# Four groups of batches instead of three in a fused attention and mixture-of-experts kernel

**Profiler page.** How to read it: one execution, slowest core, us unless ns; L and a number is a source line. 1 busy time by engine, 2 the same in 40 slices (tenths; PEclk the granted TensorE clock), 3 DMA queues, 4 the chain that set the end, 5 groups by cost and what they waited for, 6 DMA issues and landing times.

```text
span 3466.2 us, 54495 instructions
## 1 busy us (share of the span) xinstructions
PE 2288.8 (66%) x17130; PEld 1509.4 (44%) x17130; DVE 1693.4 (49%) x3598; ACT 1310.2 (38%) x2581; POOL 1500.8 (43%) x1480
## 2 busy tenths in 40 slices
PE   4765665766666666656655597499877777777720
PEld 2333333333333333333323386399755455555510
DVE  4564554545445454444434254355555555555544
ACT  1432332333333232222323375377644444454410
POOL 0235454454545445444454403100255555555567
PEclk8887877877777776777776799699977778777855
DMA  3334343343424633333363365566655666665643
GB/s 125 112 115 152 99 152 116 125 136 130 156 81 149 208 105 129 116 114 101 121 233 105 107 211 184 196 220 217 217 189 188 196 195 204 199 206 194 201 128 111
DMA packets 320384, 541.06 MB, mean 156 GB/s; under 512 B 45473, under 2 KB 166721, under 8 KB 318529
## 3 DMA queue, kind: packets, MB, share of 16 engines
q1 hardware_dynamic: 240816, 357.94, 31.3%
q0 software_dynamic: 53760, 151.06, 13.2%
q10 hardware_dynamic: 25536, 28.58, 2.4%
HBM read 292.84 MB, written 269.75 MB: 162 GB/s over the span
## 4 chain that ended last, share of the span: by engine, by line
PE 37%; issue 18%; POOL 16%; DVE 9%; DMA 6%; another core or an unknown queue 5%; SPq 5%; ACT 3%; ACTq 1%; POOLq 0%; DVEq 0%
POOL x_sorted L693 6%; PE ps L952 5%; PE ps L933 4%; PE ps L934 4%; PE ps L935 4%; SPq L521 4%; DMA qk_parts<-pbuf 3%; DVE mn L1353 2%; PE ps L995 2%; PE ps L993 2%; PE ps L994 2%; PE ps L892 2%; POOL pbuf L659 2%; POOL qf L655 2%
## 5 line engine op out<-in xcount | busy, mean ns | idle before, releaser
L1077 ACT ACTIVATE pT<-ps 128x1024 f16<-128x1024 f16 (+4 forms) x1376 | 775.0, 587 | 1175.1 <-PE ps L871 676.9
L707 POOL DMA_INDIRECT ks<-y_sorted,idx x512 | 511.4, 999 | 484.4 <-DMA y_sorted<-work 291.3
L693 POOL DMA_INDIRECT x_sorted<-xhl,idx x512 | 508.3, 993 | 375.4 <-DVE idx L1408 226.4
L1353 DVE TENSOR_REDUCE mn<-ps 128x1 f32<-128x512 f32 (+3 forms) x704 | 425.0, 636 | 478.5 <-PE ps L849 300.8
L933 PE MATMUL ps<-pT,gu_hi 128*128 128x256 f16 x1408 | 416.6, 296 | 66.4 <-issue 48.0
L869 PE MATMUL ps<-qs,ks 99*128 99x512 bf16 (+3 forms) x1024 | 340.1, 353 | 166.0 <-DMA qs<-mrow 100.5
L934 PE MATMUL ps<-pT,gu_hi 128*128 128x256 f16 x1408 | 416.9, 296 | 39.1 <-issue 37.3
L935 PE MATMUL ps<-pT,gu_lo 128*128 128x256 f16 x1408 | 416.8, 296 | 29.7 <-issue 29.2
L847 PE MATMUL ps<-ks,qs 96*128 96x512 bf16 (+3 forms) x1024 | 313.1, 343 | 62.2 <-issue 23.6
L952 PE MATMUL ps<-identh,qs 128*128 128x128 f16 x2816 | 257.7, 233 | 101.6 <-issue 72.3
L1514 DVE TENSOR_TENSOR vx<-vx 128x512 f16<-128x512 f32 x176 | 121.9, 693 | 311.0 <-ACT vx L1077 254.4
(11 more groups left out here) (172 smaller groups left out, 3718.5 us busy)
## 6 DMA issues: line engine op xcount, KB each, us to landing
qs<-x_sorted SPq DMA_DIRECT2D x352, 256.0 KB
y_sorted<-work SPq DMA_DIRECT2D x352, 256.0 KB
x_sorted<-zeros_h SPq DMA_DIRECT2D x99, 256.0 KB
qk_parts<-pbuf SPq DMA_DIRECT2D x64, 384.0 KB
qs<-qk_parts SPq DMA_DIRECT2D x64, 384.0 KB
ks<-qk_parts SPq DMA_DIRECT2D x64, 384.0 KB
qk_parts<-pbuf SPq DMA_DIRECT2D x64, 256.0 KB
attention<-yev ACTq DMA_DIRECT2D x64, 256.0 KB
```

Source lines behind the costliest of these rows:

```text
L693: pool.indirect_dma_start(xsort[g][:, :], bass.IndirectOffsetOnAxis(ap=at, axis=0), xhl[:, t, :], None).then_inc(s_scat, 16)
L707: pool.indirect_dma_start(yg[:, n % NYG, :].bitcast(I32), None, ysort[g][:, :], bass.IndirectOffsetOnAxis(ap=at, axis=0)).then_inc(s_yg[n ...
L1077: return nc.scalar.activation(o, i, f, **k)
L1353: V.tensor_reduce(mn[:, tt, h0:h0 + nh], ps[:, odd_bank("max", b, g, m), 0:nh * n].rearrange("p (a n) -> p a n", a=nh), axis=AX.X, op=ALU. ...
```

**Starting point.**

| what | value |
|---|---|
| median of 3 runs | 3466.34 us (3445.78 to 3469.54) |
| the profiled execution | 3468.0 us |
| its span | 3466.2 us |
| mean granted TensorE clock | 0.781 of full speed |
| busy share TensorE, VectorE, ScalarE, GpSimd | 66%, 49%, 38%, 43% |
| HBM read and written | 292.84 and 269.75 MB |

**Reference program.**

```python
def reference(L0_attn_x, ...):                 # x: (16, 512, 256) float32
    x = L0_attn_x
    x = _layernorm(x + attention(x))           # 16 heads of 16, rotary, causal softmax, projection
    x = _layernorm(x + ffn(x))
    return x

def ffn(x):                                    # 8192 rows
    probs = softmax(x @ gate_w.T)              # 32 experts
    top_w, top_idx = top_k(probs, 8); top_w = top_w / sum(top_w)
    comb = sum(one_hot(top_idx, 32) * top_w[..., None], axis=1)
    for guw, dw, w_e in (gate_up_w, down_w, comb.T):     # expert dimension 128
        g, u = split(x @ guw.T, 2)
        acc = acc + ((u * silu(g)) @ dw.T) * w_e[:, None]
    return acc
```

**Patch.** The batches are split into four groups of 5, 4, 4 and 3. The groups have 56, 48, 48 and 40 slots, 192 in all. The sums of the first three groups run in steps 60 to 106, 108 to 154 and 156 to 194 (160, 128 and 128 gathers), where before they ran in steps 84 to 138 and 140 to 178 (256 and 160). The sums of the last three batches stand behind the last slot in both. There is one more table and one more round of clearing (32 stores of 256 KB).

From step `COMBINE[0][0] - LAG` on, the copy of a slot's second block of results is made by ScalarE instead of VectorE (`y_on_vector`, a function of the same constant): from slot 58, before from slot 82.

```diff
-GROUPS = ((0, 8), (8, 13), (13, 16))
+GROUPS = ((0, 5), (5, 9), (9, 13), (13, 16))
 NG = len(GROUPS)
 ...
-COMBINE = ((SLOT0[1] + 4, SLOT0[2] + 2), (SLOT0[2] + 4, SLOT0[3] + 2), (SLOT0[3] + 4, SLOT0[3] + 16))
+COMBINE = [(SLOT0[g + 1] + 4, SLOT0[g + 2] + 2) for g in range(NG - 1)] + [(S + 4, S + 16)]
```

**Effect.** New time over old: 1.0207, so slower.

The changed kernel takes 3534.54 us (median of 10 runs, 3516.31 to 3542.5) against 3460.85 us for the kernel before (10 runs): a ratio of 1.0207, with a 95% interval of 1.0177 to 1.0236. The profiled execution has a span of 3535.5 us, 69 us more than before.

The account below looks back on a forecast made before the run. It took the sums, 2.04 us a gather, to pace slots after the first group: sums start near 2357 us, last slot ends near 3245, 144 us tail gives 3389, plus 10 us: about 3400 us, 8 in 10 between 3310 and 3530.

Parts of the forecast that it names:

- close to proportional to the gathers: Steps with sums: 10 us at 4.74 gathers and 8.3 us at 4.21, so 2.1 and 2.0 us for each gather.
- The prediction's 888 us for the stretch: First gather to last store: 326, 281 and 261 us for 160, 128 and 128 gathers, 20 us for steps between.
- The slots go at the pace of the sums: Slots after the first group: sums set their pace, so their start counts; 24 slots sooner, 115 us earlier.
- its rival: Slots with gathers: no engine full, times add (4.8 and about 1 us), about 3550 us; slower by over 1% 0.24.
- The 61 gathers per 100 us: Gathers with no slots beside them: 61 per 100 us, against 51 beside slots, taken to show the same pace.
- the tail behind the last store: After the last slot, near 3245 us: the tail of 96 gathers stays, 144 us, ending at 3389 us.
- attention ended: During attention: one more table and 32 more clearings, put at 10 us.
- Its claim that spreading gains nothing: Slots with gathers, rival's case: thinner spread returns nothing and 16 slots cost 77 us; slower by over 1% 0.24.

**Why the prediction was wrong.**

In a step the kernel works on one slot of two blocks; a gather fetches 128 finished rows, and eight gathers make a sum. The prediction read the stretch from the first gather to the last store as paced by the gathers, 2.04 us for each, so that it would take about as long with 130 steps as with 92 (888 us for 851) and start 115 us earlier. It forecast 3400 us, faster; the measured time is 3534.54 us, 2.07% slower than before, outside its range.

- **The main cause.** The stretch from the first gather to the last store began 112 us earlier but grew by 181 us, from 851 to 1032 us, as it held 40 more slots and the gathers in it became no cheaper. The program has GpSimd wait for VectorE's statistics of a finished sum ahead of every eighth gather, so the gathers go out in lots of eight, at times two or more of them together. Each such lot leaves TensorE idle for about half of the time from 4 to 12 us after its first gather (4.1 us in the mean), and the clock is at its lower level for 6.1 us before the next lot begins. A lot of eight costs as much in the kernel before (3.9 and 6.2 us), so spreading the gathers over more slots did not make them cheaper: with the gathers left out the stretch shrinks from 851 to 556 us with three groups (295 us, 5.7 us for each eight gathers) and from 1032 to 685 us with four (347 us, 6.7 us for each eight). With the one wait moved, so that gathers go out as buffers come free, lots of three and four leave 0.2 and 0.8 us of idle time, and the loss of the four groups is gone: they take 0.971 of the kernel before (0.9667 to 0.9752), three groups with the same move 0.9747 (0.9717 to 0.9777), where unmoved they stand 2.07% apart the other way.
- **How the loss divides.** Without gathers the four groups end 24 us behind the three (3147.68 and 3123.95 us, one run each; 28 us if each is scaled by the kernel before on its chip). The other 52 us are the gathers' higher price, 347 for 295 us. Together 76 us, against 74 us between the medians. The division is rough, as runs of the kernel before on one of those chips lie up to 21 us apart, and why eight gathers cost more in four groups than in three is not shown.
- **The step that failed: "close to proportional to the gathers".** The two windows it rested on had 4.74 and 4.21 gathers a step, and 10 and 8.3 us a step. Two points so near to each other cannot tell a price per gather from a price per slot plus a price for each lot; 4.8 us a slot and 6 to 7 us for every eighth gather give 8.4 to 8.9 and 8.0 to 8.5 us at those densities and 7.1 to 7.5 us at 3.1, where 1032 us over 134 steps are 7.7 us. The denser window, at 10 us, stays above even this sum, and at such densities the sums on VectorE have a price too: without gathers 17 and 18 slots run in 100 us with three groups, 20 and 21 with four. The prediction's 888 us for the stretch was this term, and it was 144 us short of the 1032 measured: it let the 40 more slots cost 37 us, and even without gathers they cost 129 us (685 for 556 us).
- **"The slots go at the pace of the sums"** was the wrong direction. The gathers ran at 45 per 100 us after the change and 51 before, and GpSimd's wait for VectorE grew from 94 to 167 us of 400. GpSimd waited longer when its gathers were thinned out, so it had not set the pace. This wait stood in the prediction, but only as an argument for its rival. The 61 gathers per 100 us that it took for a pace without slots came from a window with three slots in it; in the tail of the changed kernel 73 go out in 100 us.
- **The rest held.** The sums started at 2359.8 us (forecast 2357), the tail behind the last store was 143.5 us (144), and attention ended 3 us later (10). The rival that it named, the times of a slot and a gather simply adding, came to 3550 us, 15 us from the measured time. That was in part luck: its reason was not the lots of eight, and its terms were 77 us for 16 slots and 10 us for the clearing, where the runs show about 52 us for the gathers and 24 us for all the rest. Its claim that spreading gains nothing holds only with the lots of eight: without gathers the thinner spread returned about 50 of the 77 us.
- **What was not it.** In the four groups, VectorE's sums: with seven of eight narrowed from 256 to 8 columns their mean fell from 481 to 224 ns, and the kernel took 3555.91 us (one run), where the changed kernel, scaled to that chip, takes about 3560. The gathers' bytes: with gathered rows cut to an eighth of their length the gathers took 4.1% of the DMA engines' time for 17.6% in the same window, and the kernel's time was 3560.92 us (one run).
- **What stays open.** By what path a lot of gathers stalls TensorE and ScalarE was not settled. In the changed kernel the profile names nothing that TensorE waited for in 190 of the 200 us of its gaps between 2400 and 3380 us, and for part of its waits ScalarE stood on something that the trace could not name. Whether it is the row transfers or GpSimd's issuing of a gather is open too, as the run without gathers left out both. The Trainium skill says in "DMA: Bandwidth & Descriptors", section "Queues, rings and completion order", that each DMA engine goes round the queues that have work, a packet at a time. By that rule shorter rows should hold the other queues up for less time; the run with rows cut to an eighth shows no such gain, so this alone does not explain the stall.

The clock's part is a consequence, but no small one: the granted clock averages 1.00 from 4 to 8 us after a lot's first gather, where the stall begins, and 0.62 from 12 to 16 us, when TensorE is hardly idle any more. A lot of eight brings 6.1 us at the lower level; at half the speed that is worth up to 3 us by estimate, beside 4.1 us of idle time. The Trainium skill, "TensorE: Matmul & The Clock Gate", section "What's actually happening", says that "the default state is throttled, and activity releases the throttle"; the trace agrees, with 0.50 in the tail, where no matmul runs, and 1.00 in the run without gathers, where TensorE is hardly idle.

**What to carry to other kernels.**

A price per event cannot be read from the mean pace of windows of like density; look for the event's own mark in the timeline, and lay the idle time of the pacing engine over the time since each event. A wait ahead of every eighth DMA can turn a steady stream into lots even when the receiver has buffers free, and here moving that wait by five gathers was worth 4.9% of the changed kernel (0.971 for 1.0207). When a change only spreads or shifts such work, first ask whether its price depends on the spread at all.

**What the runs showed of the hardware that was not expected.**

Indirect gathers of 128 rows, issued 1.25 us apart in lots of eight, left TensorE idle for 0.41 and 0.52 of the time 4 to 8 and 8 to 12 us after the first, in part at points where the program has no wait; between the gaps it worked off an instruction or a few at a time (four transposes, a microsecond idle, four more). Lots of three, in the kernel with the wait moved, left 0.2 us of idle time each, lots of eight in the changed kernel 4.1 us. Cutting the rows to an eighth left the shares at 0.45 and 0.52. In the run with only twelve gathers TensorE was idle for 28 us of the 685 us stretch, and the granted clock was 1.00 from 2400 to 3000 us.
